# A Mamba block between two expert layers: a drive bank per half of the channels, one shared bank for turns and projections, another router, early norms, and every step placed by slot

**Trace summary.** One profiled execution on the slowest core, in us unless ns is written; L12 is line 12 of the kernel. 1 busy time (PEld: TensorE's weight loads), 2 busy tenths in 40 slices (PEclk: granted clock), 3 DMA queues, 4 the chain that ended last, 5 costly groups with the idle time before them and its releaser, 6 DMA issues.

```text
span 699.8 us, 7243 instructions
## 1 busy us (share of the span) xinstructions
PE 542.2 (77%) x1903; PEld 350.5 (50%) x1903; DVE 465.6 (67%) x889; ACT 456.0 (65%) x718; POOL 412.6 (59%) x491
## 2 busy tenths in 40 slices
PE   2698859796897867795986969869884499859992
PEld 2687746553554434454634536436551356536650
DVE  4632089677968459998595987867999689922111
ACT  2565779778694886495677867688764458525540
POOL 1114138775687425999555797447998469950414
PEclk9899969999998987997997999998997589998996
DMA  8501124412342132443124342144434063002200
GB/s 244 174 17 46 42 58 136 86 41 87 89 114 56 28 126 72 136 102 113 42 78 122 77 120 61 25 124 115 146 92 90 30 178 104 35 1 61 76 0 15
DMA packets 39861, 58.75 MB, mean 84 GB/s; under 512 B 3382, under 2 KB 22516, under 8 KB 39820
## 3 DMA queue, kind: packets, MB, share of 16 engines
q1 hardware_dynamic: 39260, 58.14, 30.3%
q10 hardware_dynamic: 560, 0.15, 0.1%
HBM read 56.84 MB, written 1.44 MB: 83 GB/s over the span
## 4 chain that ended last, share of the span: by engine, by line
PE 35%; DVE 24%; ACT 14%; POOL 14%; issue 8%; SPq 3%; DMA 1%; POOLq 0%; DVEq 0%; ACTq 0%
PE work L1007 12%; PE work L971 5%; DVE drive L665 5%; DVE drive L672 5%; PE work L972 4%; PE work L973 4%; DVE state L686 3%; POOL y_acc L459 3%; POOL seen_p L457 3%; DVE seen L678 2%; ACT decay L895 2%; ACT hid L781 2%; ACT L781 1%; PE m_bank L1063 1%; DVE gated L607 1%
## 5 line engine op out<-in xcount | busy, mean ns | idle before, releaser
L1007 PE MATMUL work<-hid,w 128*128 128x512 f32 (+1 forms) x576 | 236.5, 558 | 0.7 <-ACT hid L781 0.7
L781 ACT ACTIVATE hid<-work,cols 128x512 f32<-128x512 f32 (+1 forms) x288 | 177.8, 641 | 87.3 <-PE work L973 85.3
L971 PE MATMUL work<-x_hi,w_hi 128*128 128x512 f32 (+1 forms) x288 | 140.7, 488 | 81.0 <-DVE gated L607 59.2
L1007 PEld LDWEIGHTS work<-hid,w 128*128 128x128 f32 x576 | 110.5, 196 | 95.5 <-issue 82.9
L452 POOL TENSOR_TENSOR y_acc<-y_acc,seen 128x512 f32<-128x512 f32 (+1 forms) x75 | 79.4, 1058 | 73.0 <-DVE seen L678 72.4
L971 PEld LDWEIGHTS work<-x_hi,w_hi 128*128 128x128 f32 x288 | 63.3, 220 | 115.4 <-DVE gated L607 67.5
L972 PE MATMUL work<-x_lo,w_hi 128*128 128x512 f32 (+1 forms) x288 | 118.9, 413 | 0.0
L973 PE MATMUL work<-x_hi,w_lo 128*128 128x512 f32 (+1 forms) x288 | 118.5, 411 | 0.0
L483 POOL TENSOR_TENSOR acc<-acc,gated 128x512 f32<-128x512 f32 (+1 forms) x54 | 63.3, 1172 | 76.0 <-DVE gated L607 75.3
L607 DVE SCALAR_TENSOR_TENSOR gated<-work,cols,cwB 128x512 f32<-128x512 f32 (+1 forms) x72 | 48.5, 680 | 88.2 <-PE work L1007 88.1
L665 DVE TENSOR_TENSOR drive<-dtu,bc 128x512 f32<-128x512 f32 (+1 forms) x160 | 94.2, 589 | 5.1
(11 more groups left out here) (135 smaller groups left out, 634.1 us busy)
## 6 DMA issues: line engine op xcount, KB each, us to landing
bc<-bc_scratch SPq DMA_DIRECT2D x48, 512.0 KB, 5.1
cwB<-gate_scratch SPq DMA_DIRECT2D x28, 512.0 KB, 5.0
bc<-bc_scratch SPq DMA_DIRECT2D x32, 256.0 KB, 4.7
decay<-in_L_ffn_W SPq DMA_DIRECT2D x8, 256.0 KB, 4.6
w<-in_L_ffn_W SPq DMA_DIRECT2D x8, 256.0 KB, 5.7
cwB<-gate_scratch SPq DMA_DIRECT2D x8, 256.0 KB, 3.3
xs<-in_L_attn_hidden_states SPq DMA_DIRECT2D x3, 256.0 KB, 6.5
out<-xs SPq DMA_DIRECT2D x3, 256.0 KB, 2.3
```

The lines of the kernel that those rows point to most:

```text
L781: s.activation(hid[:, e % 2 * M + m, 0:w], work[use % WB][:, 0:w], ACT.Gelu, bias=b1_col[:, e * M + m:e * M + m + 1]).then_inc(gelu_done, 1)
L971: t_.matmul(dst, hi_w, hi_x, start=True, stop=False)
L1007: last = t_.matmul(work[use % WB][:, 0:w], w2[:, e, m, :], hid[:, e % 2 * M + m, 0:w], start=m == 0, stop=m == M - 1)
```

**Timings so far.**

- time, median of 3: 701.67 us (701.18 to 704.86)
- profiled execution, its own time: 701.62 us
- its span: 699.8 us
- mean granted TensorE clock: 0.884
- busy: TensorE, weight load: 542.2 us (77%), 350.5 us (50%)
- busy: VectorE: 465.6 us (67%)
- busy: ScalarE: 456.0 us (65%)
- busy: GpSimd: 412.6 us (59%)
- chain that ended last: PE 35%, DVE 24%, ACT 14%, POOL 14%, issue 8%

**Reference program.**

```python
# FFN: 8 experts, the best 2 of each token, hidden size 512
w = jax.nn.softmax(xf @ Wg + bg, axis=-1)
top_w, top_idx = jax.lax.top_k(w, 2)
top_w = top_w / (top_w.sum(axis=-1, keepdims=True) + EPS_GATE)
cw = jnp.zeros((T, 8)).at[jnp.arange(T)[:, None], top_idx].add(top_w)
for e in range(8):
    h = jax.nn.gelu(xf @ W1[e] + b1[e], approximate=False)
    out = out + cw[:, e:e + 1] * (h @ W2[e] + b2[e])
out = layernorm(out) * gamma + beta
...
# Mamba: 256 inner channels (two halves of 128), 16 states
x, z = jnp.split(hidden_states @ in_proj_w, 2, axis=-1)
x = jax.nn.silu(causal_conv4(x) + conv_b)
dt_low, Bm, Cm = jnp.split(x @ x_proj_w, [64, 80], axis=-1)
dt = jax.nn.softplus(dt_low @ dt_proj_w + dt_bias)
def step(h, inp):
    dA = jnp.exp(dt_t[:, :, None] * A)
    dBu = dt_t[:, :, None] * B_t[:, None, :] * u_t[:, :, None]
    h = dA * h + dBu
    return h, jnp.einsum('bdn,bn->bd', h, C_t)
y = (scan(step) + D_param * x) * jax.nn.silu(z)
return y @ out_proj_w
```

**Modification.**

- Each half of the channels gets its own PSUM bank for the drive. A pair now makes both drives, scans half 1, then half 0, then multiplies half 0 by C. GpSimd multiplies and adds in the new order.
- The two banks for turns, router and projections become one; each use of it by TensorE waits for the reader of the use before.
- The router finds the second maximum with running counts over 8 values instead of 64 comparisons of each token; its scratch no longer lies in the output tile.
- Norms of the first passes 1 to 4 are all made in slot 0.
- Every step (norm, turn, gate, projection, store and so on) has its own place in each slot, at the grain of a step instead of a tick. The two gates of a quarter had stood at steps 12 and 16 of it. The pairs are placed anew (still 80); one is left for the gap before slot 7.

```diff
+FIRST_NORMS = 6
+TAKEN = -3.0e38
...
-ELEVEN = (1, 2, 4, 5, 6, 8, 9, 10, 12, 13, 14)
-PAIR_TICKS = {1: (10, 11, 13, 14, 15),
-              2: tuple(range(16)),
-              3: tuple(range(13)) + (14, 15),
-              4: ELEVEN, 5: ELEVEN, 6: ELEVEN,
-              7: (1, 2, 4, 5, 6, 8, 9, 10, 12)}
-GAP = {0: 0, 7: 2, 8: 0}
-PRE = ("norm", "apply", "turn", "x_hi", "split", "logits", "top", "exp", "rest", "turn_cw", "cw_copy", "spread")
-EARLY = (6, 7, 8, 8, 9, 10, 11, 11, 12, 13, 13, 14)
-PRE_AT = {k: EARLY for k in range(1, 7)}
-FRONT = ("stats", "apply", "turn", "xm_hi", "xm_lo", "in0", "x0", "in1", "x1", "in2", "z0", "in3", "z1",
+PAIR_TICKS = {1: (10, 13, 14, 15),
+              2: (0, 1, 5, 6, 6, 6, 7, 8, 9, 9, 11, 12, 14, 15),
+              3: (1, 1, 2, 2, 5, 5, 6, 6, 6, 7, 8, 9, 9, 12, 13, 14),
+              4: (1, 1, 4, 4, 4, 8, 8, 9, 10, 10, 13, 13, 13),
+              5: (1, 2, 3, 6, 6, 8, 9, 10, 12, 12, 13, 13, 14, 15, 15),
+              6: (3, 3, 5, 5, 9, 10, 12, 13, 14),
+              7: (2, 3, 6, 7, 8, 11, 12, 15)}
+GAP = {0: 0, 7: 1, 8: 0}
...
+PRE = ("norm", "rstd", "apply", "turn", "x_hi", "split", "logits", "top", "exp", "rest", "turn_cw", "cw_copy", "spread")
+PRE_AT = {1: (40, 40, 43, 45, 46, 51, 53, 57, 59, 59, 61, 63, 60),
...
+OUT = ("turn_out", "norm", "rstd", "apply", "affine")
+OUT_AT = {0: (2, 5, 0, 9, 12),
+          1: (8, 5, 5, 14, 11),
...
-SHORT = (16, 20, 22, 22, 20, 24, 24, 27, 27, 29, 29, 31, 31, 33, 33, 35, 35, 37, 37, 38, 40)
-LONG = (16, 23, 25, 25, 24, 27, 27, 29, 29, 31, 31, 32, 32, 34, 34, 36, 36, 38, 38, 39, 40)
...
+FRONT_AT = {0: (1, (17, 21, 21, 23, 23, 17, 25, 23, 26, 24, 26, 24, 26, 26, 26, 27, 28, 28, 33, 32, 36, 39)),
...
+AFTER = ("proj", "m_add")
+AFTER_AT = {0: (2, (62, 62)),
...
+GATE_AT = {0: (14, 14),
+           1: (11, 12),
...
+    def gates_at(k, step):
+        return [2 * j + i for j in range(E // 2) for i in (0, 1) if STEPS // (E // 2) * j + GATE_AT[k][i] == step]
...
-        f_bank = ctx.enter_context(nc.psum_tensor("f_bank", [P, UT], F32))
-        m_bank = ctx.enter_context(nc.psum_tensor("m_bank", [P, UT], F32))
+        bank = ctx.enter_context(nc.psum_tensor("bank", [P, UT], F32))
         dtu = [ctx.enter_context(nc.psum_tensor(f"dtu{i}", [P, UT], F32)) for i in range(H)]
-        drive = ctx.enter_context(nc.psum_tensor("drive", [P, UT], F32))
+        drive = [ctx.enter_context(nc.psum_tensor(f"drive{i}", [P, UT], F32)) for i in range(H)]
...
-            def pair(q):
+                g.tensor_tensor(nm[:, cut], nm[:, cut], rs[:, cut], ALU.mult).then_inc(done, 1)
+            def pre_rstd(k):
+                rstd(k, tile0(k), tiles(k), f_mv, f_rs, f_nm, f_moment, rstd_f)
+            def pair1(q):
+                u, n = q // NS, q % NS
+                w = width(u)
+                pool.wait_ge(scanned1, q + 1)
+                wait(pool, added1, q)
+                if LEAVES[u]:
+                    g.tensor_copy(carry[:, UNITS[u][0], 1, n:n + 1], state[:, q % 2, w - 1:w]).then_inc(carried_p, 1)
+                g.tensor_tensor(seen_p[:, 0:w], state[:, q % 2, 0:w], bc[:, q % BCR, 1, 0:w], ALU.mult).then_inc(seen_p_made, 1)
+            def pair2(q):
...
-                pool.wait_ge(scanned, H * q + 2)
-                wait(pool, added1, q)
-                if LEAVES[u]:
-                    g.tensor_copy(carry[:, UNITS[u][0], 1, n:n + 1], state[:, q % 2, w - 1:w]).then_inc(carried_p, 1)
-                g.tensor_tensor(seen_p[:, 0:w], state[:, q % 2, 0:w], bc[:, q % BCR, 1, 0:w], ALU.mult).then_inc(seen_p_made, 1)
...
+                        if k == 0 and step == M * FIRST_NORMS:
+                            for i in range(1, K):
+                                if not second(i):
+                                    pre_rstd(i)
...
             def route_rest(k):
                 a = tiles(k)
-                mine = lg[:, 0:a, :].rearrange("p a (e b) -> p a e b", b=1).to_broadcast([P, a, E, E])
-                other = lg[:, 0:a, :].rearrange("p a (b e) -> p a b e", b=1).to_broadcast([P, a, E, E])
-                d, ti = diff[:, 0:a, :], ties[:, 0:a, :]
-                d4 = d.rearrange("p a (e j) -> p a e j", e=E)
-                wait(dve, ffn_added, k - 1)
-                tr = tri[:, :, :].rearrange("p (a e) j -> p a (e j)", a=1).to_broadcast([P, a, E * E])
-                v.tensor_tensor(d4, other, mine, ALU.subtract).then_inc(route, 1)
+                s_, eq, n, p, l = (flat(x[:, 0:a, :]) for x in (sh, same, count, pick, left))
+                keep = flat(run[:, 0:a, :])
+                dve.wait_ge(route, ROUTE * k + 3)
+                v.tensor_scalar(eq, s_, 0.0, None, ALU.is_equal).then_inc(route, 1)
                 dve.wait_ge(route, ROUTE * k + 4)
-                v.scalar_tensor_tensor(ti, d, 0.0, tr, ALU.is_equal, ALU.mult).then_inc(route, 1)
+                v.tensor_tensor_scan(n, keep, eq, 0.0, ALU.mult, ALU.add).then_inc(route, 1)
                 dve.wait_ge(route, ROUTE * k + 5)
-                v.scalar_tensor_tensor(d, d, 0.0, ti, ALU.is_gt, ALU.add).then_inc(route, 1)
+                v.scalar_tensor_tensor(p, n, 1.0, eq, ALU.is_equal, ALU.mult).then_inc(route, 1)
                 dve.wait_ge(route, ROUTE * k + 6)
-                v.tensor_reduce(over[:, 0:a, :], d4, AX, ALU.add).then_inc(route, 1)
+                v.scalar_tensor_tensor(l, p, TAKEN, s_, ALU.mult, ALU.add).then_inc(route, 1)
+                dve.wait_ge(route, ROUTE * k + 7)
+                v.tensor_reduce(top2[:, 0:a], left[:, 0:a, :], AX, ALU.max).then_inc(route, 1)
+                dve.wait_ge(route, ROUTE * k + 8)
+                v.tensor_tensor(same[:, 0:a, :], left[:, 0:a, :], wide(top2, a), ALU.is_equal).then_inc(route, 1)
+                dve.wait_ge(route, ROUTE * k + 9)
+                v.tensor_tensor_scan(n, keep, eq, 0.0, ALU.mult, ALU.add).then_inc(route, 1)
+                dve.wait_ge(route, ROUTE * k + 10)
+                v.scalar_tensor_tensor(l, n, 1.0, eq, ALU.is_equal, ALU.mult).then_inc(route, 1)
+                dve.wait_ge(route, ROUTE * k + 11)
+                v.tensor_tensor(p, p, l, ALU.add).then_inc(route, 1)
                 dve.wait_ge(exps, k + 1)
-                dve.wait_ge(route, ROUTE * k + 7)
-                v.scalar_tensor_tensor(flat(num[:, 0:a, :]), flat(over[:, 0:a, :]), 2.0, flat(ex[:, 0:a, :]),
-                                       ALU.is_lt, ALU.mult).then_inc(route, 1)
+                dve.wait_ge(route, ROUTE * k + 12)
+                v.tensor_tensor(num[:, 0:a, :], pick[:, 0:a, :], ex[:, 0:a, :], ALU.mult).then_inc(route, 1)
                 v.tensor_reduce(whole[:, 0:a], ex[:, 0:a, :], AX, ALU.add)
-                dve.wait_ge(route, ROUTE * k + 8)
+                dve.wait_ge(route, ROUTE * k + 13)
                 v.tensor_reduce(den[:, 0:a], num[:, 0:a, :], AX, ALU.add).then_inc(route, 1)
-                dve.wait_ge(route, ROUTE * k + 9)
+                dve.wait_ge(route, ROUTE * k + 14)
                 v.scalar_tensor_tensor(den[:, 0:a], whole[:, 0:a], EPS_GATE, den[:, 0:a],
                                        ALU.mult, ALU.add).then_inc(route, 1)
-                dve.wait_ge(route, ROUTE * k + 10)
+                dve.wait_ge(route, ROUTE * k + 15)
                 v.reciprocal(den[:, 0:a], den[:, 0:a]).then_inc(route, 1)
-                dve.wait_ge(route, ROUTE * k + 11)
+                dve.wait_ge(route, ROUTE * k + 16)
                 wait(dve, cw_turned, k)
-                v.tensor_tensor(cw[:, 0:a, :], num[:, 0:a, :], wide(den, a), ALU.mult).then_inc(route, 1)
+                v.tensor_tensor(cw[:, 0:a, :], num[:, 0:a, :], wide(den, a), ALU.mult).then_inc(routed, 1)
...
+                a0, a1 = drive[0][:, 0:w], drive[1][:, 0:w]
+                d1, d0 = decay[:, H * q % DEC, 0:w], decay[:, (H * q + 1) % DEC, 0:w]
+                first = [carry[:, b, h, n:n + 1] if GOES_ON[u] else 0.0 for h in range(H)]
                 if n == 0:
                     make_dtu(u)
                     dve.wait_ge(dtu_made, u + 1)
                 dve.wait_ge(bc_loaded[q % BCR], 16 * (q // BCR) + 16)
-                for h in range(H):
-                    i = H * q + h
-                    if h == 0:
-                        wait(dve, scanned, i)
-                    else:
-                        dve.wait_ge(seen_made, q + 1)
-                        if LEAVES[u]:
-                            dve.wait_ge(carried, carries(u, n) + 1)
-                    v.tensor_tensor(drive[:, 0:w], dtu[h][:, 0:w], bc[:, q % BCR, 0, 0:w], ALU.mult).then_inc(driven, 1)
-                    dve.wait_ge(driven, i + 1)
-                    dve.wait_ge(decay_made, i + 1)
-                    first = carry[:, b, h, n:n + 1] if GOES_ON[u] else 0.0
-                    if h == 0:
-                        if GOES_ON[u]:
-                            dve.wait_ge(carried, carries(BEFORE[u], n) + 1)
-                        v.tensor_tensor_scan(drive[:, 0:w], decay[:, i % DEC, 0:w], drive[:, 0:w], first,
```

(220 more changed lines are left out.)

226 lines of the change are left out of this document (115 added, 111 removed), and 9 rows, old and new, of tables (FRONT_AT, PRE_AT).

**Predicted.** It took the order in which in-order engines meet as the bound, no engine being full: 701.7 - 18 - 3 - 2 - 3 + 6, written as 680, rounded up to 682 us, between 664 and 700.

**After the run.** The kernel now needs 8.6% less time.

The kernel went from 701.72 us to 641.46 us, median of four (640.33 to 645.63): ratio 0.914, 95% interval 0.909 to 0.919. The prediction of 682 us had the direction right and about a third of the size: 20 us instead of 60.

The account below looks back on a forecast made before the run.

Parts of the forecast that it names:

- overlap: Several of the freed waits were said to overlap, so the sum written as 680 us was rounded up to 682.
- A pair is bound by throughput: VectorE, 4.9 us per 512-token pair, scan to scan: second drive bank only lets half 1 reach GpSimd earlier, fractions of a microsecond.
- the order in which in-order engines meet: No engine is full; TensorE waited 59.2 us before hidden layers for VectorE gates and 25.6 us for normalised inputs.
- A third of that wait, 18 us: Gates moved within their quarter by slot take back about 18 of TensorE's 59.2 us before hidden layers, not more.
- The pairs are only a constraint on the gates: VectorE's pairs still had to be fitted between the gates, so the gates' gain was held to about 18 us.
- The single bank costs 6 us: Turns, router and projections of two streams queue behind each other's readers in one bank: 6 us charged.
- The prediction's way to the other side: Single bank ties Mamba's front to the router: nine slots stall 3 us more, gates gain half; about 712 us; slower 0.11.
- The gap before slot 7 loses a pair, worth 3 us: Before slot 7, where TensorE waited 12.5 us, one pair of 4.9 us goes, of which 3 us is counted.
- The router saves about 1 us of VectorE per slot: Wide router operations traded for more small ones: about 1 us less VectorE per slot, 3 us in all reaching the end.
- The early norms, 2 us: Norms made early take their waits off the first slots, 2 us.

**Why the prediction was right in direction and a third of the size.**

The main cause of the measured 60 us is that the steps of four in-order engines were placed to fit each other. With the changed kernel's new parts and every place put back, the kernel took 723.1 us; with all new places it took 641.5. With the old banks kept, the new places (with the new router and the early norms) took the kernel from 701.9 to 662.4 us. The second cause is the drive bank per half with its new order inside a pair: put back alone, it costs 21.5 us (663.0 against 641.5). What each is worth depends on the order in which they come: places first, they give 39.5 us and the drive banks 21.5; parts first, the parts lose 21 us against the kernel before and the places give 81.6.

The prediction's sum goes places first, so it can be held against the runs term by term. Its terms give 701.7 - 26 + 6 = 681.7, not the 680 that it writes, so its 682 leaves out nothing for overlap. The places, router and early norms were 26 us in it (18 + 3 + 3 + 2) and measured 39.5; the single bank was a loss of 6 us and measured 0.6, less than the runs can tell from nothing; the drive banks were nothing and measured 21.5. These three differences are the 40 us between 681.7 and 641.5.

- *A pair is bound by throughput, so the second drive bank takes nothing from VectorE's work.* Wrong, and the step that failed most: a term put at nothing that measured 21.5 us. A pair went from 4.90 to 4.36 us, though its five recorded lengths are nearly the same. Before, each of the five operations had to wait for the one just in front (drive and scan start 0.73 us apart); now two drives and two scans stand beside each other and overlap (two drives start 0.60 us apart). Only the product by C still follows its own scan. Over the 48 pairs of 512 tokens this is 26 us of VectorE's time, and its busy time is 470.9 us with one drive bank and 442.5 with two. It reaches the end because gates come sooner: TensorE's wait for them is 25.0 us with one drive bank and 12.0 with two. The prediction had taken the 4.9 us from scan to scan as the engine's floor; the recorded lengths sum to 4.66 us, and even those overlap.
- *What bounds the kernel: the order in which in-order engines meet, seen in TensorE's 59.2 us of waits for gates.* Right. That wait fell to 12.0 us. TensorE's idle time fell by 42.1 us in all, since other waits of it rose, and its busy time by 19.2.
- *A third of that wait, 18 us, comes back through the gates' places.* The mechanism was right and the size too small. The gates put back alone cost 35 us (676.6). The prediction read one row of waits and took a fraction of it. The tables of places moved everything that can stand ahead of a gate on VectorE: with the same number of pairs in each slot but spread evenly over the ticks, the kernel took 690.3 us, and TensorE waited 39.5 us for gates.
- *The pairs are only a constraint on the gates.* Wrong: put back alone, the pairs' places cost 62 us (703.3), the larger of the two tables tried alone, but they pay only in company. At their new ticks with all other places old, the kernel took 731.5 us, 8 more than with them old too. With the gates and the projections behind the pairs new as well it took 710.9. The last 69 us come only when norms, fronts, turns and output steps are placed too.
- *The single bank costs 6 us.* Nothing that can be measured at the new places: 663.0 us with it and one drive bank, 662.4 with two banks and one drive bank. The prediction's way to the other side (the single bank ties two streams together, 27 us of stalls, 712 us in all) did happen at the old places: there the kernel took 723.1 us, and TensorE waited 24.5 us before the turns and logits of the experts' stream for readers in Mamba's, waits that the kernel before does not have. That the bank is the whole of the 21 us lost there was not tried.
- *The gap before slot 7 loses a pair, worth 3 us.* TensorE's wait there fell from 12.5 to 10.0 us, 2.5 us, which fits; it was not tried alone. But slot 7 itself went from 82.6 to 68.1 us, which was not in the sum.
- *The router saves about 1 us of VectorE per slot.* Wrong in size: its replaced operations sum to 25.5 us before and 24.3 after over nine slots, 1.2 us in all. Some of the ten small operations fall beside one of GpSimd's and then take up to 1.3 us instead of 0.2. What the router is worth to the end was not tried alone.
- *The early norms, 2 us.* Not tried alone.
- *Left out: the clock.* TensorE's granted clock rose from 0.884 to 0.921 with no change in its products, and they took 19.2 us less. In the kernel before, the granted clock is 1.00 (2.4 GHz) from 520 to 531 us, where hidden products last 0.39 to 0.40 us; then TensorE stands for 12.5 us before slot 7, and from 549.7 to 555 us the granted clock is 0.50 (1.2 GHz) and the same products last 0.63 us (window: its length, busy times, granted clock, DMA share, GB/s):

```profile
520.00:531.00 11.00, 11.00 (x37) 6.69 (x36) 10.51 (x13) 10.58 (x16) 9.21 (x8) 1.00 0.40 90
549.67:555.00 5.33, 4.18 (x10) 2.79 (x10) 4.95 (x8) 4.46 (x7) 1.27 (x1) 0.50 0.01 2
```

Waits taken from TensorE thus can pay a second time; how much of the 60 us comes this way was not separated.

**What to carry to other kernels.**

When several in-order engines share one list of steps, do not price a new placement by a share of one row of waits. One table can lose when moved alone (the pairs: 8 us slower) and be worth all of the gain when moved last (62 us faster). So test a placement as a whole, and against the same parts at the old places. Do not take the time of a chain of operations that wait for one another as the engine's floor: put independent operations next to each other, give each its own buffer, and the neighbours overlap (here 4.36 us for a pair instead of 4.90).

**What the runs showed of the hardware.**

- VectorE starts an operation 0.60 us after another of 128x512 that lasts 0.69 us by the records, when it waits for nothing of it, and 0.73 us after when it has to wait for it; for a scan of 1.27 us it is 1.19 and 1.32 to 1.39 us. The router's small operations in SBUF show the same: 0.23 us from one (396.06 us) to the next, which waits for it, and 0.10 us from one (397.30 us) to the next, which does not. The Trainium skill, "VectorE: DVE Perf Modes", section "The DRAIN you can't avoid", says of eight copies, with a semaphore after each or only after the last, that the semaphore costs nothing extra. Here a wait on the operation just in front costs 0.13 to 0.20 us at 128x512, and the measurement decides.
- A router operation on 32 values per partition in SBUF took about 0.2 us alone and up to 1.3 us beside GpSimd. The timeline of both engines in the changed kernel:

```profile
387.96 1.27 POOL L537 TENSOR_TENSOR y_acc<-y_acc,seen_p 128x512 f32<-128x512 f32 x1
388.06 1.22 DVE L659 TENSOR_TENSOR sh<-lg,top 128x32 f32<-128x32 f32 x1
```

It ends within 0.05 us of GpSimd's (389.28 and 389.23). The drive's products of 128x512, with an operand in PSUM, take 0.70 us at most. The Trainium skill, "SBUF — State Buffer", section "Who interferes with whom", says that a VectorE `tensor_tensor` with both inputs in SBUF contends with GpSimd's reads, and the trace agrees. A small router operation is therefore not priced by its width.
